# The last ten attention steps in pairs: scores of two steps, then values of two

## The diff under test

TensorE's steps 0 to 20 stay as they are, and so does step 21 up to its value products. From there on two steps are taken together: the scores of steps s and s+1, then the value products of steps s-2 and s-1, five times. The output products stand elsewhere by this: before, those of group 0 stood behind the values of step 19, of group 1 behind step 21, of group 2 behind step 28; now behind those of steps 20, 22 and 29. The other engines' programs are not changed.

```diff
-        for step in range(N_STEP):
+        for step in range(FREE + 1):
             g, kt = step // KT, step % KT
             if kt == 0:
                 pe.wait_ge(max_placed, 16 * (g + 1))
...
                 attend(step - LAG)
             if step in OUT_AT:
                 output_product(OUT_AT[step])
+        scores_again(FREE + 1)
+        attend(FREE + 1 - LAG)
+        for first in range(FREE + LAG, N_STEP, LAG):
+            for step in range(first, first + LAG):
+                if step % KT == 0:
+                    pe.wait_ge(max_placed, 16 * (step // KT + 1))
+                scores_again(step)
+            for step in range(first, first + LAG):
+                attend(step - LAG)
+                if step - 1 in OUT_AT:
+                    output_product(OUT_AT[step - 1])
         for step in range(N_STEP - LAG, N_STEP):
             attend(step)
         output_product(ET - 1)
```

## What the kernel has to compute

```python
a = _layer_norm(audio_kv, ln_gamma, ln_beta)
Q = (hidden_states @ Wq.T).reshape(B, Tt, HEADS, HEAD_DIM).transpose(0, 2, 1, 3)
K = (a @ Wk.T).reshape(B, Ta, HEADS, HEAD_DIM).transpose(0, 2, 1, 3)
V = (a @ Wv.T).reshape(B, Ta, HEADS, HEAD_DIM).transpose(0, 2, 1, 3)
scores = jnp.einsum('bhtd,bhsd->bhts', Q, K) * scale
attn = jax.nn.softmax(scores, axis=-1)
out = jnp.einsum('bhts,bhsd->bhtd', attn, V)
out = out.transpose(0, 2, 1, 3).reshape(B, Tt, D) @ Wo.T
return hidden_states + jnp.tanh(gate) * out
```

## The kernel as it stood

| | |
|---|---|
| median of 3 runs | 298.88 us |
| lowest | 297.56 us |
| the profiled execution's own time | 300.45 us |
| its span on the slowest core (core 3) | 298.7 us |
| spans of the 8 cores | 292.8 to 298.7 us |
| busy: PE, DVE, ACT, POOL | 277.1, 193.7, 103.7, 118.2 us |
| busy in 280 to 284 us of the span: PE, ACT, POOL | 4.00, 3.00, 3.70 us |
| granted TensorE clock in 264 to 292 us | 1.00 |

### Profiler output for the unedited kernel

The page is one execution under the profiler, slowest core; times in us unless marked ns, Lnnn a source line. Parts: engine busy times, 40 slices in busy tenths (PEclk is TensorE's granted clock), DMA queues, the critical chain, the costliest instruction groups (busy, mean ns, idle before and its releaser), DMA issues.

```text
span 298.7 us, 3987 instructions; the slowest of 8 cores (292.8 to 298.7 us)
## 1 busy us (share of the span) xinstructions
PE 277.1 (93%) x1482; PEld 169.1 (57%) x1482; DVE 193.7 (65%) x347; ACT 103.7 (35%) x168; POOL 118.2 (40%) x77
## 2 busy tenths in 40 slices
PE   7588999999799999999999999997999999999892
PEld 6543556864354535544568568875557554547561
DVE  0675579499959999994443483259776868760404
ACT  1171023686322201012340452136114556454640
POOL 1002545035443585543651000400007968486750
PEclk9799899999699999999999999999999999999999
DMA  5999965736829358203001938820121840000001
GB/s 102 317 319 344 329 197 123 168 105 173 215 53 276 101 134 223 61 1 141 0 0 7 265 85 189 184 54 2 37 69 31 182 143 3 2 2 0 3 2 70
DMA packets 16036, 35.20 MB, mean 118 GB/s; under 512 B 2590, under 2 KB 4543, under 8 KB 15760
## 3 DMA queue, kind: packets, MB, share of 16 engines
q1 hardware_dynamic: 15664, 34.40, 42.4%
q10 hardware_dynamic: 352, 0.54, 0.8%
HBM read 26.72 MB, written 1.05 MB: 93 GB/s over the span
## 4 chain that ended last, share of the span: by engine, by line
PE 76%; DVE 14%; DMA 3%; issue 3%; ACT 3%; POOL 0%; SPq 0%; DVEq 0%
PE bank L1118 11%; PE bank L1332 10%; PE bank L1379 9%; PE bank L1494 5%; PE bank L1513 5%; PE bank L1129 5%; PE bank L1470 4%; DVE mx L1049 3%; PE bank L1163 3%; PE bank L1245 3%; DVE st L904 3%; DMA xtok<-in_xtok 3%; PE bank L1313 3%; PE bank L1529 3%; PE bank L1297 2%
## 5 line engine op out<-in xcount | busy, mean ns | idle before, releaser
L551 POOL TENSOR_TENSOR rs<-st,r_sb 128x514 f32<-128x514 f32 x32 | 38.2, 1195 | 46.5 <-DVE st L904 40.5
L1049 DVE TENSOR_REDUCE mx<-bank 128x1 f32<-128x512 f32 x64 | 42.1, 685 | 14.9 <-PE bank L1470 14.7
L795 ACT ACTIVATE pt<-bank 128x1024 f32<-128x1024 f32 x32 | 32.8, 1024 | 24.4 <-PE bank L1494 24.3
L904 DVE TENSOR_TENSOR_SCAN st<-bank,kv 128x256 f32<-128x256 f32 x64 | 40.4, 673 | 0.0
L585 POOL TENSOR_TENSOR acc<-acc,pt 128x1024 f32<-128x1024 f32 x15 | 35.8, 2388 | 2.6 <-ACT pt L795 1.7
L1470 PE MATMUL bank<-k_rows,q_rows 97*128 97x512 f32 x64 | 30.1, 511 | 2.4 <-DVE mx L1049 2.2
L1332 PE MATMUL bank<-w_Wv,c 128*128 128x512 f32 x64 | 30.9, 600 | 0.0
L1379 PE MATMUL bank<-c,w_Wk 128*128 128x512 f32 x64 | 29.9, 594 | 0.0
L1494 PE MATMUL bank<-q_rows,k_rows 98*128 98x256 f32 x128 | 24.2, 311 | 0.0
L1494 PEld LDWEIGHTS bank<-q_rows,k_rows 98*128 98x128 f32 x128 | 17.4, 188 | 11.3 <-issue 9.1
L894 DVE TENSOR_TENSOR kv<-vb,bank 128x512 f32<-128x512 f32 x32 | 21.7, 682 | 1.8
(11 more groups left out here) (184 smaller groups left out, 464.0 us busy)
## 6 DMA issues: line engine op xcount, KB each, us to landing
vb<-v_rows SPq DMA_DIRECT2D x16, 512.0 KB, 8.0
k_rows<-k_part SPq DMA_DIRECT2D x48, 128.0 KB
w_Wv<-in_Wv SPq DMA_DIRECT2D x2, 1024.0 KB, 16.9
w_Wk<-in_Wk SPq DMA_DIRECT2D x2, 1024.0 KB, 10.3
ctok<-in_ctok SPq DMA_DIRECT2D x2, 1024.0 KB, 17.2
w_Wo<-in_Wo SPq DMA_DIRECT2D x2, 1024.0 KB, 13.9
w_Wr<-in_Wr SPq DMA_DIRECT2D x1, 1024.0 KB, 16.5
w_Wg<-in_Wg SPq DMA_DIRECT2D x1, 1024.0 KB, 20.4
```

The lines of the kernel that those rows point to most:

```text
L551: pool.tensor_tensor(rs[:, u % NRS], st[:, u % 2], r_sb[:, u // NPAIR, :].unsqueeze(1).to_broadcast([P, PAIR, OWN]), ALU.mult).then_inc(rs ...
L795: act.activation(pt[step % NPT][:].rearrange("p (e j) q -> p e (j q)", e=2), bank[:, e:e + 2, :], ACT.Exp, scale=SCALE).then_inc(exp_done, 1)
L904: ins = dve.tensor_tensor_scan(st[:, u % 2, i, 1:OWN], bank[:, WPS + m // 2, m % 2 * KV:(m % 2 + 1) * KV], kv[:, u % 2, i, :], 0.0, ALU.mu ...
L1049: dve.reduce_max(mx[:, g % 2, i % HALF, n:n + 1], bank[:, tile % 2, :], AX.X).then_inc(scores_read, 1)
```

## Forecast, written ahead of the run

TensorE was taken to bound the last ten attention steps; savings of 0.4 (scores), 0.7 (values) and 0.4 us (copy) less 0.4 us of stalls gave 1.1 us, from 298.88 to 297.7 us, range 296.1 to 299.5.

## On the chip

Change in run time: -0.4%.

The changed kernel took 298.07 us (median of 22 runs) against 298.93 us of the kernel before in the same comparison; the ratio is 0.996, with a 95 % interval of 0.9943 to 0.9976. By the ratio that is 1.2 us less, between 0.7 and 1.7 us. The forecast was 297.7 us.

What follows compares the result with a forecast made beforehand.

Steps and rivals of the forecast that it cites:

- The score products: Last ten attention steps: ten score groups fall from 6.13 to 5.75 us when scores follow scores, 0.4 us less.
- The way to the other side: Second scores of all five pairs wait for exponentials and expose their weight load, neighbours no cheaper: 1.1 us more, 300.0 us.
- The value products: Last ten attention steps: five value groups fall from 0.57 to 0.43 us each, 0.7 us less.
- What the switch is: TensorE's changes of product kind: 0.67 against 0.48 us for scores, 0.57 against 0.43 us for values, read as exposed first weight load.
- The copy: Step 26: scores of step 27 run while value products wait for ScalarE to copy out the group before, about 0.4 us less.
- The stalls: Second scores of the last pairs wait for exponentials, 0.1 to 0.2 us each, together about 0.4 us more.
- GpSimd: Its three additions of 7.33 us, ended near 288 us and needed near 290 us, stay just ahead.
- The sum: Terms together, 0.4+0.7+0.4-0.4: 1.1 us less, all on the path that ends the kernel.

## Looking back

### Why the kernel became faster by so little, point by point

**The main cause.** The last ten attention steps became 0.75 us shorter, in a kernel of 299 us, mostly because one pair, steps 26 and 27, lets TensorE compute scores while ScalarE copies the finished group out of its bank. With that pair alone in the kernel before, the stretch fell from 23.79 to 22.98 us, 0.81 us. With a pair one step later, where there is no copy, it fell by 0.34 us. So the copy is worth 0.47 us and a saved round trip between score and value products about 0.33 us. All other pairs together, without this one, gave 0.06 us.

**How the account closes.** Write a block for each run of score or output products between value products. The kernel before has 11 blocks from step 21 on, the changed one 9, since output products that stand between the two value groups of a pair form a block of their own. That gives 2 x 0.33 = 0.66 us. The copy gives 0.48 us, the length of the four score products that now run during it. Against this stand two waits for exponentials, 1.28 instead of 1.15 us in steps 22 and 23, and 1.41 instead of 1.15 us in steps 28 and 29: 0.39 us. 0.66 + 0.48 - 0.39 = 0.75 us, as measured. The same account gives 22.38 us with the output products moved behind both value groups of their pair (7 blocks, same stalls), as was forecast before that run, and it took 22.38 or 22.39 us; with all pairs but that of steps 26 and 27 (10 blocks, no copy, 0.27 us of stalls) it gives 23.73 us, and it took 23.71 to 23.74 us. That last stall was read from its trace afterwards; before the run I had expected 23.58 us.

**The score products (right).** The forecast was 0.4 us saved from scores that follow scores. Ten groups fell from 6.15 us to 5.75 us without their stalls. The way to the other side that the forecast named, a wait and an exposed load in all five pairs and no cheaper neighbours, 1.1 us more in all, did not come: two pairs waited, 0.39 us together, and the cheaper neighbours showed up.

**The value products (mis-sized).** The forecast took 0.7 us from five second value groups at 0.43 us instead of 0.57 us. In two of the five pairs an output product stands between the two value groups, and the group behind it again took 0.57 us; the same then holds for the value products of step 30. That leaves three pairs, 0.42 us, less 0.14 us for step 30: 0.28 us. With the output products moved behind the pair the stretch fell by another 0.66 us, to 22.38 us: twice 0.14 us for the value products and twice 0.19 us for the scores that now follow output products.

**What the switch is (price right, reason right in part).** The forecast read the difference, 0.2 us in a group of scores and 0.14 us in one of values, as the exposed load of the first weights. The price belongs to a change of the form in which the array is used: four heads side by side with 32 columns each for values and their sums, all 128 columns for scores and outputs. Scores behind output products cost 0.48 us and values behind sums 0.43 us; only behind the other form do they cost 0.67 and 0.57 us. The weight loads of the kernel before, on the slowest core, show where the time goes (start, length, idle before):

```profile
283.59 0.16 PEld L1513 LDWEIGHTS bank<-pt,vals 128*32 128x32 f32 x8
284.16 0.54 PEld L1494 LDWEIGHTS bank<-q_rows,k_rows 98*128 98x128 f32 x4 [0.41 <-issue]
284.83 0.16 PEld L1513 LDWEIGHTS bank<-pt,vals 128*32 128x32 f32 x8
285.40 1.59 PEld L1529 LDWEIGHTS bank<-o,w_Wo 128*128 128x128 f32 x8 [0.41 <-issue]
287.02 0.64 PEld L1494 LDWEIGHTS bank<-q_rows,k_rows 98*128 98x128 f32 x4
```

Within one form a load starts within 0.01 us of the start of a product before it, also from output products to scores. Behind a change no load starts for 0.31 us from the start of the last value product, or 0.21 us from the start of the last score product. Between products of one form these starts lie 0.20 and 0.12 us apart, so the round trip loses 0.20 us there. The other 0.13 us is lost behind the first product of a form: the second score product starts 0.22 us behind the first, where others start 0.12 us apart, and the second instructions of the values 0.22 us behind the first ones instead of 0.20 us. That part fits the exposed load that the forecast named, since first load and first product are recorded together there; no run separates it. With score and value products taken one by one both directions took about 0.31 us from start to start, since every score product is then a first one and adds its 0.10 us to the 0.21 us behind it. There an added round trip cost 0.51 us, not 0.33 us, and 0.70 us more per step went into lost overlap between the four heads, 19.6 us over nine steps.

The Trainium skill, TensorEngine Tiling (Array Packing), Key Properties, says "Mode switching requires drain". This trace agrees, with 0.31 us and 0.21 us in which no load of the new form starts. That the pause is a drain of the array is the Trainium skill's word; the traces show only its length and where it stands.

**The copy (right, slightly under).** 0.4 us was forecast, 0.47 us measured. What the forecast took as given is that the copy must stand there. Chain of waits before (start, length, what), and the copy in ScalarE's timeline, on the slowest core:

```profile
277.56 0.86 PE bank L1501 x16
278.42 0.68 PE bank L1494 x4
...
279.87 0.64 PE bank L1513 x8
280.51 0.67 PE bank L1494 x4
```

```profile
279.13 0.60 ACT L793 ACTIVATE o<-bank 128x512 f32<-128x512 f32 x1 [1.08 <-PE bank L1494]
```

The sums that the copy needs ended at 278.42 us, but ScalarE started it at 279.13 us, after 1.08 us of idling. Its program has the wait for the scores of step 26 ahead of the copy, in both kernels (after the change it idled 3.55 us there). Behind the sums alone the copy could end, with its 0.61 us and its hand-over of 0.14 us, about 0.7 us earlier, an estimate from these rows: nearly the whole wait without any new order on TensorE. No run tested this.

**The stalls (size right by luck, place wrong).** 0.4 us was forecast, 0.1 to 0.2 us in each of the last pairs, and 0.39 us measured, but in two pairs only: 0.13 us in steps 22 and 23, 0.26 us in steps 28 and 29, and none in the last pair. The forecast took two exponentials at 2.06 us, twice the length of one; back to back they took 1.94 us, under the 2.15 us of a pair on TensorE, which fits the last pair's running without a stall. The larger stall follows the copy, behind which ScalarE ran four exponentials without a gap.

**GpSimd (right for the sum, a wait missed).** The additions were said to stay just ahead of the last sum. They did: they ended at 285.20 us and the first product of that sum started at 286.59 us. Not foreseen was that the last exponential waits 0.74 us for an addition. TensorE needed that exponential's result only nearly 2 us after it was there, so nothing of it reached the end.

**The sum.** 1.1 us was forecast for this part, 0.75 us came. The whole kernel's 1.2 us has an interval from 0.7 to 1.7 us, which holds both. That the whole kernel came so close to the forecast is luck and no proof of the terms: the value products were over-sized by 0.4 us. Where the 0.45 us between 0.75 and 1.2 us comes from, or whether it is more than scatter, stays open.

### What to carry to other kernels

Count the changes between products that use all columns of the array and products packed into parts of it, and put products of one form next to each other, output products too; here each round trip between such groups cost 0.33 us. Look first for a wait whose length a neighbour step can fill without losing anything: one such pair gave more than all five. Look also at what stands ahead of the awaited work in its engine's program, here a wait for scores that the copy does not need. Where whole times scatter by the clock, measure a fixed stretch between two named products on every core; here it repeated within 0.04 us and told apart orders that the whole times could not.

### What was not expected

The last output products ran at half clock on many cores. On core 0 of the changed kernel they took 3.02 us, on the slowest core 1.99 us. TensorE had waited 2.3 us for VectorE ahead of them, on both cores. The view by stretches of core 0 (stretch and its length in us, busy us and instructions of each engine, granted clock, DMA share, GB/s):

```profile
284.00:286.00 2.00, 0.50 (x2) 0.48 (x3) 1.41 (x2) 0.00 (x0) 0.00 (x0) 1.00 0.00 0
286.00:288.00 2.00, 2.00 (x7) 1.49 (x6) 0.75 (x1) 0.00 (x0) 0.00 (x0) 0.58 0.00 0
288.00:290.00 2.00, 0.52 (x2) 0.00 (x0) 0.75 (x1) 0.00 (x0) 0.00 (x0) 0.50 0.34 131
```

The granted clock falls to 0.50, 1.2 GHz, while the products run. Over the cores of the kernel before these products took 1.99 us four times and 3.52 to 3.68 us four times. With the output products moved behind the pair it was 1.99 us on seven of eight cores; whether that order causes it was not tested.

That four packed heads overlap so fully was not in my mind either: eight instructions started within about 0.26 us, two of one head within 0.24 us.
